# A decoder layer on 8 cores: the last three blocks of the gate's first weight loaded in single rows, two under way

## The chip, the cores and the metric

The kernel runs on the 8 cores of one Trainium2 chip. Each core computes 256 of the 2048 tokens (4 sequences of 512), with 256 tokens before them as its window, and no core talks to another. The metric is the device time of the slowest core in microseconds. One execution was also recorded by the profiler; views below are of its slowest core, core 4, unless another is named.

## The reference, cut to what is computed

One decoder layer in fp32: gated delta-rule attention, cross-attention to a context of 1601 tokens, and a feed-forward network, each with a residual and a layer norm. The change lies in the gate of the attention.

```python
paths = jnp.stack([fir_short(v), fir_middle(v), fir_long(v), delta_path, v], axis=3)      # 5 paths of 4 heads x 64

def _stats(t):                      # four numbers per token, head and path, each repeated 64 times
    m, v, a = mean(t), mean(t * t), mean(abs(t))
    nrm = sqrt(sum(t * t))
    s = concatenate([broadcast_to(x, t.shape) for x in (m, v, a, nrm)], -1)
    return s.reshape(t.shape[0], t.shape[1], -1)

stats_flat = concatenate([_stats(paths[..., p, :]) for p in range(5)], -1)                 # 5 x 1024 columns
gate_in = concatenate([hs, stats_flat], -1)
logits = gelu(gate_in @ gW1 + gb1) @ gW2 + gb2                                             # gW1: 5376 x 512
```

Since a statistic is repeated over 64 columns, the kernel needs the sum of the 64 rows of gW1 that it meets, and not the rows themselves.

## The kernel before

Everything is written out by hand: five queues (SyncE, GpSimd, ScalarE, VectorE, TensorE), each with its instructions in a fixed order and waits on semaphores between them. No scheduler and no planner stands behind it; the order of the text is the order of the queue.

The rows of gW1 that belong to path p are 1024 rows of 512 floats, 2 MB. `load_w1(queue, p)` brings them in with one transfer: partition i gets rows 8i to 8i+7, so 16 KB in one piece per partition. There are two slots of this size in the arena (`w1_raw`, `W1_SLOTS`); path p goes to slot p % 2. On GpSimd `sum_w1(p)` adds the eight rows up in 4 + 2 + 1 additions of 128x512 (`W1_ADDS` = 7, semaphore `w1_add`), into `w1_part`. On TensorE `sum_statistics(2)` multiplies a path's part by `expand` (line 817), which sums groups of eight partitions; it is called five times, for path 0 at about 47 us, path 1 at 49, path 2 at 81, path 3 at 85 and path 4 at 90 us of the profiled execution.

SyncE's queue sets when the loads go out. Paths 0 and 1 and the filter taps are issued in the first 8 us. Then it waits for `m2_mm` (a step of the triangular inverse on TensorE, line 839) and for path 0's additions, and issues paths 2 and 3, then gW2 (the 40 KB of the gate's second weight), waits for path 2's additions and issues path 4 into the slot that path 2 leaves. Behind that stand, on the same queue: `send_fir(sp, 0)` (line 287), which moves half of the filtered values into their place as soon as the filters (TensorE line 800) are done and copied out (`fir_act`, `fir_dve`); then the part of gW1 for the hidden states (`w1_x`, line 365), the output and cross-attention weights, the transposed context (line 376, after all 35 additions), and the feed-forward weights. The other half of the filtered values goes out from ScalarE's queue.

What waits for the filtered values is ScalarE's `sq_fir` (line 561) and VectorE's `fir_sum` (line 1363). Their sums end in the square root of line 568, and TensorE turns the statistics (line 1042) after it, ahead of the gate's multiplications.

In the stretch of the change, 40 to 76 us, TensorE works on the query projection, the last steps of the inverse (line 859), the windows of the filters (80x128 transposes, line 753, each group of four copied out by ScalarE, line 489), the filters (80x24 products, line 800), small products (line 889) and the products of the delta rule's parts (128x128, line 907). TensorE has about 4,000 instructions of its own, nearly all of them small.

Of the kernel before, what the change touches and what calls it, by code (L numbers as in the profile page):

```python
# [11 lines left out]
P = 128  # L12
CORES = 8
NB, L, D, H = 4, 512, 256, 4
# [21 lines left out]
NPATH = 5  # L36
DELTA, VALUE = 3, 4
NSTAT = 4
HF = 2 * D
HM = HF // P  # L40
ROWS = 8
W1_SLOTS = 2
W1_ADDS = 7
S_CTX = 1601
KV = [min(P, S_CTX - P * i) for i in range(-(-S_CTX // P))]
HID = 768
# [13 lines left out]
def sl(buf, p0, n, off, *dims):  # L60

    pitch = buf.ap[0][0]
    return bass.AP(buf.tensor, buf.offset + p0 * pitch + off, [[pitch, n]] + [[s, c] for s, c in dims])


def dr(x, off, *dims):

    return bass.AP(x.tensor, off, [[s, c] for s, c in dims])
# [9 lines left out]
def build(nc, a, out):  # L78
    with ExitStack() as ctx:
# [4 lines left out]
        def sem(name):  # L84
            return ctx.enter_context(nc.semaphore(name))
# [34 lines left out]
        def path(t, first, count):  # L120
# [50 lines left out]
        w1_raw = new(W1_SLOTS * ROWS * HF)  # L171
# [31 lines left out]
        trans_mm, trans_ready, chain_mm, state_ready = sem("trans_mm"), sem("trans_ready"), sem("chain_mm"), sem("state_ready")  # L203
        q_less_mm, q_less_ready, o_local_mm, o_mm, o_ready = (
            sem("q_less_mm"), sem("q_less_ready"), sem("o_local_mm"), sem("o_mm"), sem("o_ready"))
        w1_in = [sem(f"w1_in{i}") for i in range(NPATH)]
        w1_add, w1x_in, w2_in, w1s_mm, w1s_ready = (
            sem("w1_add"), sem("w1x_in"), sem("w2_in"), sem("w1s_mm"), sem("w1s_ready"))
        sq_ready, stat_sum, sqrt_st, st_mm, statsT_ready = (
# [80 lines left out]
        def load_w1(queue, p):  # L290

            s = p % W1_SLOTS
            queue.dma_start(sl(w1_raw, 0, P, s * ROWS * HF, (1, ROWS * HF)),
                            dr(a["gW1"], (D + p * ROWS * P) * HF, (ROWS * HF, P), (1, ROWS * HF))).then_inc(w1_in[p], 16)

        FIR_BANK = (3, 0, 2, 3)

        WIN_BANK = NWIN // CT // 2 * (4, 5) + NWIN // CT // 2 * (5, 3)
# [31 lines left out]
        def _(sp):  # L330
# [12 lines left out]
            def load_taps(ct):  # L343
# [6 lines left out]

            sp.wait_ge(m2_mm, 1)
            sp.wait_ge(w1_add, W1_ADDS)
            load_w1(sp, 2)
            sp.wait_ge(w1_add, 2 * W1_ADDS)
            load_w1(sp, 3)
            sp.dma_start(sl(w2_sb, 0, P, 0, (H * NPATH, HM), (1, H * NPATH)),
                         a["gW2"].rearrange("(m p) n -> p m n", p=P)).then_inc(w2_in, 16)
            sp.wait_ge(w1_add, 3 * W1_ADDS)
            load_w1(sp, 4)

            sp.wait_ge(fir_act, FGROUPS // 2)
            sp.wait_ge(fir_dve, FGROUPS // 2)
# [11 lines left out]

            sp.wait_ge(w1_add, W1_ADDS * NPATH)
            sp.dma_start(sl(ctx_t, 0, P, 0, (S_CTX, CT), (1, S_CTX)),
                         dr(a["ctxT"], 0, (S_CTX, P), (P * S_CTX, CT), (1, S_CTX))).then_inc(ctxt_in, 16)

            for i, (w, name) in enumerate(((w_g, "wgT"), (w_u, "wuT"), (w_d, "wdT"))):
                n = a[name].shape[1]  # L380
                sp.dma_start(sl(w, 0, P, 0, (n, CT * HID // n), (1, n)).bitcast(I32),
                             a[name].rearrange("(c p) n -> p c n", p=P)).then_inc(int_in[i], 16)
            n = S_CTX // P
# [9 lines left out]
        @block.gpsimd  # L393
        def _(pool):
            adds = [0]

            def sum_w1(p):

                s = p % W1_SLOTS
                pool.wait_ge(w1_in[p], 16)  # L400
                r0 = s * ROWS * HF
                for n in (4, 2, 1):
                    if adds[0]:
                        pool.wait_ge(w1_add, adds[0])
                    for i in range(n):
                        x = sl(w1_raw, 0, P, r0 + i * HF, (1, HF))
                        y = x if n > 1 else sl(w1_part, 0, P, p * HF, (1, HF))
                        pool.tensor_tensor(y, x, sl(w1_raw, 0, P, r0 + (n + i) * HF, (1, HF)), ALU.add).then_inc(w1_add, 1)  # L408
                    adds[0] += n

            pool.memset(scratch, 0.0).then_inc(made, 1)
            pool.memset(u_all, 0.0).then_inc(made, 1)
            pool.memset(st, 0.0).then_inc(made, 1)

            pool.wait_ge(s_par, 16)
            pool.wait_ge(s_const, 16)
            for k in range(CONV_K):
                pool.tensor_scalar(diag(k), ident, conv_w(3, CONV_K - 1 - k), None, ALU.mult).then_inc(made, 1)
            pool.tensor_tensor(eye2, consts[:, IDENT:IDENT + C], consts[:, IDENT + C:IDENT + 2 * C], ALU.add
                               ).then_inc(made, 1)  # L420

            sum_w1(0)
            sum_w1(1)

            pool.wait_ge(s_step, 3)
            for i in range(TW // 2):
                pool.wait_ge(k_kept, i + 1)
                pool.tensor_tensor(sl(vk, 0, P, uw_of(2 * i, 0, 1), (2 * DV, 2 * H), (1, DV)),
                                   sl(k_tok, 0, P, 2 * i * D, (DV, 2 * H), (1, DV)),
                                   sl(s2neg, 0, P, 2 * i * H, (1, 2 * H), (0, DV)), ALU.mult).then_inc(kb_ready, 1)  # L430
            for p in range(2, NPATH):
                sum_w1(p)
            pool.wait_ge(wo_in, 16)
            pool.tensor_scalar(w_o, w_o, par[:, NORM:NORM + 1], None, ALU.mult).then_inc(wo_scaled, 1)

            pool.wait_ge(bvo_ready, 1)
            pool.wait_ge(x1T_mm, TQ)
            x = sl(x1, 0, P, 0, (D, TQ), (1, D))
            pool.tensor_tensor(x, x, sl(b_vo, 0, P, 0, (0, TQ), (1, D)), ALU.add).then_inc(x1_bias, 1)  # L439
# [241 lines left out]
        def _(pe):  # L681
# [127 lines left out]
            def sum_statistics(count):  # L809
                for i in range(done_w1s[0], done_w1s[0] + count):  # L810
# [4 lines left out]
                    if half == 0:  # L815
                        pe.wait_ge(w1_add, W1_ADDS * (p + 1))
                    last = pe.matmul(bank(W1S_BANK, 0, P, half * D, (1, D)), sl(expand, 0, P, p * P, (1, P)),  # L817
# [884 lines left out]
```

## Time and profile before

| what | us |
|---|---|
| median of the runs | 178.79 (178.10 and 179.48) |
| the profiled execution | 174.51 |
| span of its slowest core (core 4) | 172.6 |
| spans of its eight cores | 163.8 to 172.6 |
| TensorE busy on core 4 | 147.3 (85%) |
| GpSimd busy on core 4 | 53.5 (31%) |

The span runs from the first instruction of a core to its last; 1.9 us of the profiled execution's 174.51 lie around it. "Granted clock" is the share of TensorE's full speed (2.4 GHz) that it was given in a stretch; 0.5 is the lower level, 1.2 GHz.

### The profile page before, as it was taken

What the parts mean: (1) busy time and instruction counts of PE and PEld (TensorE: products, weight loads), DVE (VectorE), ACT (ScalarE), POOL (GpSimd) and SP (SyncE); (2) the same over time, 40 slices, a digit from 0 to 9 for tenths busy, and PEclk for the clock granted to TensorE, in tenths of its full rate; (3) what the DMA queues carried; (4) which work ended last, traced back from release to release, by engine and by line L of the source; (5) the groups of instructions that cost most, each with busy time, mean ns of one, the idle gap of its engine ahead of it and who ended that gap; (6) DMA issues with size and microseconds to landing.
All of it is one profiled execution on the core that took longest, in us unless ns stands there. A gap on an engine that the chain in (4) does not pass through costs nothing.

```text
span 172.6 us, 4560 instructions; the slowest of 8 cores (163.8 to 172.6 us)
## 1 busy us (share of the span) xinstructions
PE 147.3 (85%) x2010; PEld 116.1 (67%) x2010; DVE 80.4 (47%) x208; ACT 69.0 (40%) x129; POOL 53.5 (31%) x51
## 2 busy tenths in 40 slices
PE   7799999498867797879998999669869999899990
PEld 5349655376754696768876888343445799899970
DVE  1069688745660552026595084481263406034333
ACT  3046034942534971100315674130176383144420
POOL 5061992992009999992030000000020000000000
PEclk9997599969996857699999999975999999999999
DMA  5999999602998076007899999300000000000001
GB/s 121 264 320 327 315 189 155 142 21 65 311 289 325 5 239 254 4 7 177 252 262 221 277 375 343 106 0 0 0 8 0 0 0 4 0 0 0 4 0 61
DMA packets 9986, 23.49 MB, mean 136 GB/s; under 512 B 1549, under 2 KB 7758, under 8 KB 9166
## 3 DMA queue, kind: packets, MB, share of 16 engines
q1 hardware_dynamic: 8574, 22.01, 43.4%
q10 hardware_dynamic: 1392, 1.18, 3.0%
q8 instruction: 16, 0.26, 0.7%
q14 instruction: 4, 0.03, 0.1%
HBM read 22.14 MB, written 0.26 MB: 130 GB/s over the span
## 4 chain that ended last, share of the span: by engine, by line
PE 79%; issue 7%; ACT 6%; DMA 4%; DVE 3%; SPq 0%; DVEq 0%
PE psum L1119 7%; PE psum L1141 7%; PE psum L1192 6%; PE psum L696 6%; PE psum L753 4%; PE psum L800 4%; PE psum L907 4%; DMA arena<-in_xT_dram 4%; PE psum L1200 3%; PE psum L685 3%; PE psum L817 3%; PE psum L1004 2%; PE psum L1064 2%; PE psum L767 2%; PE psum L725 2%
## 5 line engine op out<-in xcount | busy, mean ns | idle before, releaser
L408 POOL TENSOR_TENSOR arena<-arena 128x512 f32<-128x512 f32 x35 | 43.7, 1274 | 20.0 <-DMA arena<-in_gW_dram 18.9
L452 ACT ACT_TABLE_LOAD x12 | 15.4, 1283 | 2.5 <-issue 2.3
L1119 PE MATMUL psum<-arena 128*128 128x512 f32 (+1 forms) x32 | 15.0, 618 | 1.4 <-ACT arena L609 1.4
L696 PE MATMUL psum<-arena 128*128 128x512 f32 (+1 forms) x24 | 12.3, 653 | 1.0 <-DMA arena<-in_xT_dram 1.0
L685 PE MATMUL psum<-arena 128*128 128x256 f32 x42 | 12.0, 438 | 1.2 <-DVE arena L1206 1.2
L753 PE MATMUL psum<-arena 128*80 128x128 f32 x64 | 10.1, 307 | 3.4 <-issue 2.9
L439 POOL TENSOR_TENSOR arena<-arena 128x512 f32<-128x512 f32 x1 | 1.3, 1269 | 37.4 <-PE psum L1101 37.4
L1141 PE MATMUL psum<-arena 128*128 128x128 f32 (+1 forms) x104 | 12.2, 276 | 0.0
L1119 PEld LDWEIGHTS psum<-arena 128*128 128x128 f32 x32 | 6.6, 225 | 8.3 <-issue 6.5
L1141 PEld LDWEIGHTS psum<-arena 128*128 128x128 f32 (+1 forms) x104 | 11.8, 192 | 0.3 <-ACT arena L641 0.3
L489 ACT ACTIVATE arena<-psum 80x512 f32<-80x512 f32 x16 | 9.0, 603 | 6.7 <-PE psum L753 6.7
L753 PEld LDWEIGHTS psum<-arena 128*80 128x80 f32 x64 | 7.3, 130 | 5.9 <-issue 3.6
L685 PEld LDWEIGHTS psum<-arena 128*128 128x128 f32 x42 | 9.2, 224 | 2.8 <-DVE arena L1206 1.2
L1192 PE MATMUL psum<-arena 128*128 128x128 f32 x96 | 11.0, 275 | 0.0
L1192 PEld LDWEIGHTS psum<-arena 128*128 128x128 f32 x96 | 11.0, 192 | 0.1
L800 PE MATMUL psum<-arena 80*32 80x24 f32 x512 | 7.3, 209 | 3.0 <-issue 2.3
L1222 DVE SCALAR_TENSOR_TENSOR arena<-psum,arena 128x511 f32<-128x511 f32 (+2 forms) x9 | 6.6, 747 | 6.7 <-ACT arena L456 6.5
L800 PEld LDWEIGHTS psum<-arena 80*32 80x32 f32 x512 | 6.4, 130 | 4.5 <-issue 3.0
L696 PEld LDWEIGHTS psum<-arena 128*128 128x128 f32 x24 | 5.2, 238 | 5.4 <-issue 3.6
L604 ACT ACTIVATE arena<-arena 128x1 f32<-128x1 f32 x6 | 1.8, 294 | 13.2 <-DVE arena L1535 13.2
L907 PE MATMUL psum<-arena 128*128 128x128 f32 x32 | 7.0, 386 | 0.0
L1574 DVE TENSOR_REDUCE arena<-psum 128x1 f32<-128x512 f32 (+1 forms) x8 | 4.2, 568 | 5.1 <-PE psum L1119 5.1
(201 smaller groups left out, 257.5 us busy)
## 6 DMA issues: line engine op xcount, KB each, us to landing
arena<-in_gW_dram SPq DMA_DIRECT2D x5, 2048.0 KB, 13.2
arena<-in_taps_dram SPq DMA_DIRECT2D x2, 960.0 KB, 28.8
arena<-in_ctxT_dram SPq DMA_DIRECT2D x1, 1601.0 KB, 14.8
arena<-in_ctx_dram SPq DMA_DIRECT2D x1, 1536.0 KB
arena<-in_wgT_dram SPq DMA_DIRECT2D x1, 768.0 KB, 16.3
arena<-in_wuT_dram SPq DMA_DIRECT2D x1, 768.0 KB, 17.4
arena<-in_wdT_dram SPq DMA_DIRECT2D x1, 768.0 KB, 18.6
arena<-in_xT_dram SPq DMA_DIRECT2D x2, 256.0 KB, 5.7
```

Source lines behind the costliest of these rows:

```text
L408: pool.tensor_tensor(y, x, sl(w1_raw, 0, P, r0 + (n + i) * HF, (1, HF)), ALU.add).then_inc(w1_add, 1)
L452: act.activation(scratch[:, i:i + 1], scratch[:, 0:1], function)
L489: act.activation(sl(win, 0, WIN, ct * P * BLK + b * WPB, (BLK, P), (1, WPB)), bank(WIN_BANK[w], 0, WIN, 0, (1, P), (P, WPB)), ACT.Copy).th ...
L685: pe.matmul(bank(into, 0, P, 0, (1, 2 * P)), warm[:, 0:P], warm, start=True, stop=True, skip_group_check=True)
L696: last = pe.matmul(bank(PROJ_BANK[n], 0, P, 0, (1, size + before)), sl(w_in, 0, P, k * 3 * D + proj * D + ct * P, (1, P)), sl(xT, 0, P, k ...
L753: last = pe.transpose(bank(WIN_BANK[w], 0, WIN, i * P, (1, P)), sl(vT, 0, P, ct * W + first, (1, WIN)), ident)
L800: last = pe.matmul(bank(FIR_BANK[u], BLK * h, BLK, j * FB * NF, (1, FB * NF)), sl(win, 0, WIN, c * BLK, (1, BLK)), sl(taps, 0, WIN, c * FB ...
L907: last = pe.matmul(bank(4 + t, 0, P, h * 2 * DV, (1, 2 * DV)), sl(u_all, 0, P, (t * H + h) * P, (1, P)), sl(vk, 0, P, uw_of(t, h, 0), (1, ...
L1119: last = pe.matmul(bank(4 * t + c, 0, P, 0, (1, w)), sl(qk, 0, P, k * Q + t * P, (1, P)), sl(ctx_t, 0, P, k * S_CTX + off, (1, w)), start= ...
L1141: last = pe.matmul(bank(2 * t, 0, P, m * P, (1, P)), sl(ctx_n, 0, kv, g * D + m * P, (1, P)), sl(pT, 0, kv, g * Q + t * P, (1, P)), start= ...
L1192: last = pe.matmul(bank(FFN_BANK[n], 0, P, i * P, (1, P)), sl(w, 0, P, k * HID + m * P, (1, P)), sl(x2T, 0, P, k * Q + t * P, (1, P)), sta ...
L1222: dve.scalar_tensor_tensor(out=y, in0=bank(PROJ_BANK[n], 0, P, 0, (1, W - k)), scalar=conv_w(n, CONV_K - 1 - k), in1=y, op0=ALU.mult, op1= ...
```

## The change

Paths 0 and 1 (`WHOLE` = 2) are loaded as before. Paths 2, 3 and 4 are each loaded with eight transfers of 128x512 floats: 2 KB per partition, 256 KB in all. Their order is row 0, row 4, row 1, row 5, and so on, since the first additions add row i and row i + 4. Rows of the first half count on one semaphore (`w1_first_rows`), rows of the second half on another (`w1_last_rows`), and SyncE waits for the row before on the same semaphore ahead of each: at most two rows are on their way at a time. GpSimd's first four additions of such a path wait for their own two rows each, and no longer for the whole path. Nothing is computed otherwise; additions, their number and their order are the same.

```diff
+WHOLE = 2
-        w1_in = [sem(f"w1_in{i}") for i in range(NPATH)]
+        w1_in = [sem(f"w1_in{i}") for i in range(WHOLE)]
+
+        row_in = [sem("w1_first_rows"), sem("w1_last_rows")]
...
+        def rows_before(p):
+
+            return (p - WHOLE) * ROWS // 2
+
+        def load_w1_rows(queue, p):
+
+            s = p % W1_SLOTS
+            for i in range(ROWS // 2):
+                for half in range(2):
+                    r, before = i + half * ROWS // 2, rows_before(p) + i
+                    if before:
+                        queue.wait_ge(row_in[half], 16 * before)
+                    queue.dma_start(sl(w1_raw, 0, P, (s * ROWS + r) * HF, (1, HF)),
+                                    dr(a["gW1"], (D + p * ROWS * P + r) * HF, (ROWS * HF, P), (1, HF))).then_inc(row_in[half], 16)
...
             sp.wait_ge(m2_mm, 1)
             sp.wait_ge(w1_add, W1_ADDS)
-            load_w1(sp, 2)
+            load_w1_rows(sp, 2)
             sp.wait_ge(w1_add, 2 * W1_ADDS)
-            load_w1(sp, 3)
+            load_w1_rows(sp, 3)
             sp.dma_start(sl(w2_sb, 0, P, 0, (H * NPATH, HM), (1, H * NPATH)),
                          a["gW2"].rearrange("(m p) n -> p m n", p=P)).then_inc(w2_in, 16)
             sp.wait_ge(w1_add, 3 * W1_ADDS)
-            load_w1(sp, 4)
+            load_w1_rows(sp, 4)
...
-                pool.wait_ge(w1_in[p], 16)
+                if p < WHOLE:
+                    pool.wait_ge(w1_in[p], 16)
                 r0 = s * ROWS * HF
                 for n in (4, 2, 1):
                     if adds[0]:
                         pool.wait_ge(w1_add, adds[0])
                     for i in range(n):
+                        if p >= WHOLE and n == ROWS // 2:
+                            for half in range(2):
+                                pool.wait_ge(row_in[half], 16 * (rows_before(p) + i + 1))
```

On SyncE's queue (SP), from the filter taps to the context: the lines are those of each kernel, `in_gW_dram` is gW1 (and, as 128x4x20, gW2), and the 128x1x192 rows are `send_fir`. Before:

```order
8 L346 DMA arena<-in_taps_dram 80x3072 x2
9 L293 DMA arena<-in_gW_dram 128x4096 [waits w1_add,m2_mm]
10 L293 DMA arena<-in_gW_dram 128x4096 [waits w1_add]
11 L356 DMA arena<-in_gW_dram 128x4x20
12 L293 DMA arena<-in_gW_dram 128x4096 [waits w1_add]
13 L287 DMA arena<-arena 128x1x192 [waits fir_dve,fir_act]
```

With the change, the same place, cut where the pattern goes on (the last two rows of path 3, gW2, the first three of path 4 and its last one, `send_fir`):

```order
23 L311 DMA arena<-in_gW_dram 128x512 [waits w1_first_rows]
24 L311 DMA arena<-in_gW_dram 128x512 [waits w1_last_rows]
25 L374 DMA arena<-in_gW_dram 128x4x20
26 L311 DMA arena<-in_gW_dram 128x512 [waits w1_first_rows,w1_add]
27 L311 DMA arena<-in_gW_dram 128x512 [waits w1_last_rows]
...
33 L311 DMA arena<-in_gW_dram 128x512 [waits w1_last_rows]
34 L290 DMA arena<-arena 128x1x192 [waits fir_dve,fir_act]
```

Three issues have become 24, all but the first two of them with a wait for a row to land, and they stand ahead of `send_fir` and all that follows it.

On GpSimd (POOL), the additions of path 2, which follow two products for the keys (line 428 before). Before:

```order
24 L428 TENSOR_TENSOR arena<-arena 128x8x64 [waits k_kept]
25 L408 TENSOR_TENSOR arena<-arena 128x512 [waits w1_add,w1_in2]
26 L408 TENSOR_TENSOR arena<-arena 128x512 x3
27 L408 TENSOR_TENSOR arena<-arena 128x512 [waits w1_add]
28 L408 TENSOR_TENSOR arena<-arena 128x512
```

With the change:

```order
24 L450 TENSOR_TENSOR arena<-arena 128x8x64 [waits k_kept]
25 L430 TENSOR_TENSOR arena<-arena 128x512 [waits w1_last_rows,w1_first_rows,w1_add]
26 L430 TENSOR_TENSOR arena<-arena 128x512 [waits w1_last_rows,w1_first_rows] x3
27 L430 TENSOR_TENSOR arena<-arena 128x512 [waits w1_add]
28 L430 TENSOR_TENSOR arena<-arena 128x512
```

The order of the additions stays; each of the first four now has its own wait for two rows.

## Rows read from the trace of the kernel before

**Rows 1.** Span and mean granted TensorE clock of the two slowest cores.

```profile
core 3: 170.6 us, clock 0.915
core 4: 172.6 us, clock 0.911
```

**Rows 2.** Chain that ended last, core 4: start us, us, what.

```profile
42.50 1.45 issue
...
50.20 2.86 issue
...
59.62 0.53 issue
...
68.02 1.80 issue
...
76.42 1.47 issue
```

**Rows 3.** Windows of core 4: us, PE busy, granted clock, DMA share, GB/s.

```profile
50.20:53.05 2.85, 0.00 (x0) 0.99 1.00 397
53.05:56.40 3.35, 3.20 (x14) 0.50 0.72 268
...
59.80:66.60 6.80, 6.45 (x194) 0.50 0.74 267
```

**Rows 4.** DMA queues of core 4: packets, MB, share; 44 to 50.2 us, then 50.2 to 53.1.

```profile
q1 hardware_dynamic: 113, 1.72, 98.6%
...
q1 hardware_dynamic: 77, 1.13, 97.3%
q8 instruction: 1, 0.02, 2.0%
```

**Rows 5.** The chain's waits for instructions: two on core 0, then one on core 6.

```profile
46.94 2.86 issue
66.44 2.47 issue
...
63.98 0.63 issue
```

**Rows 6.** Timeline of SyncE's queue: start us, us, line, operation.

```profile
40.46 0.82 SPq L293 DMA_DIRECT2D arena<-in_gW_dram  x2
...
60.63 0.33 SPq L293 DMA_DIRECT2D arena<-in_gW_dram  x1
...
76.27 3.25 SPq L287 DMA_DIRECT2D arena<-arena  x4
```

**Rows 7.** DMA issues: KB each, us from issue to landing.

```profile
arena<-in_gW_dram SPq DMA_DIRECT2D x1, 512.0 KB, 6.6
...
arena<-in_Wk_dram ACTq DMA_DIRECT2D x1, 256.0 KB, 3.7
...
out_dram<-arena SPq DMA_DIRECT2D x2, 128.0 KB, 1.7
...
arena<-in_params_dram SPq DMA_DIRECT2D x1, 38.5 KB, 2.4
```

**Rows 8.** Windows of line 907 alone: us, PE busy, PEld busy, clock, DMA share, GB/s.

```profile
62.94:64.95 2.01, 2.01 (x8) 1.71 (x8) 0.50 0.95 399
...
73.05:74.37 1.32, 1.32 (x8) 1.13 (x8) 0.83 0.00 0
```

**Rows 9.** Timeline of core 4 from the filtered values to the turned statistics.

```profile
83.92 0.95 DVE L1363 TENSOR_REDUCE arena<-arena 128x12 f32<-128x768 f32 x1 [0.33 <-DMA arena<-arena]
...
90.36 1.03 PE L817 MATMUL psum<-arena 128*128 128x256 f32 x4
...
93.06 0.28 ACT L568 ACTIVATE arena<-arena 128x40 f32<-128x40 f32 x1 [1.04 <-DVE arena L1429]
...
94.77 0.38 PE L1042 MATMUL psum<-arena 128*128 128x128 f32 x2
```

**Rows 10.** Timeline of GpSimd: the additions of paths 2 to 4, 1.27 us each.

```profile
51.69 26.97 POOL L408 TENSOR_TENSOR arena<-arena 128x512 f32<-128x512 f32 x21 [11.72 <-DMA arena<-in_gW_dram]
```

## The prediction

> **What bounds the kernel now.** I read the spans of the cores first: core 4 sets the time [rows 1], and of the profiled execution's 174.51 us its span is 172.6. Then the chain that ended last. Nearly all of it is TensorE, so a transfer counts only where TensorE, or somebody it waits for, stands still for it. In the stretch of the change no instruction on the chain waits for gW1: path 2 to 4 are added up long before TensorE asks for them. The last addition ends at 51.69 + 26.97 = 78.66 us [rows 10], and the last call of `sum_statistics` is at 90.36 [rows 9]. So a shorter or longer wait of GpSimd is worth nothing by itself; there are 11.7 us of room.
>
> What the chain does show there are pieces called "issue": TensorE waits for nothing that is a semaphore. Five of them lie between 42 and 78 us, 1.45, 2.86, 0.53, 1.80 and 1.47 us [rows 2]. The queue table tells what they are. Instructions come by DMA too; queue 8 carries them in packets of about 0.02 MB [rows 4], and I take it to be TensorE's. From 44 to 50.2 us gW1 had 98.6% of the engines' time and not one instruction packet came through; in the next 2.9 us one did, beside 77 packets of gW1, and TensorE stood from 50.20 to 53.05 [rows 2, 4]. The same stretch by windows: no matmul at all, DMA share 1.00 at 397 GB/s, and then the granted clock is 0.50, the 1.2 GHz level, for the next window [rows 3]. So this wait is instructions queued behind 4 MB of weights. The piece at 68.02 comes as path 4's 2 MB ends (issued at 60.63 [rows 6]). The pieces at 42.50 and 76.42 have no bulk before them: 1.45 and 1.47 us is what a fetch costs in a dense run of small matmuls with free DMA engines. I read core 0 the same way: 2.86 at 46.94 and 2.47 at 66.44; core 6, whose path 4 had just landed, has only 0.63 for the latter [rows 5].
>
> **The change, part by part,** against core 4 of the profiled execution.
>
> 1. The wait at 50.20. With two rows under way an engine has at most 512 KB / 16 = 32 KB queued, where it had 256 KB (4 MB / 16). At the 397 GB/s of rows 3 that is 1.3 us ahead of an instruction packet instead of 10.6. The request must have been queued some time before 50.20, and a packet that is a few us earlier comes in time. I take -2.5 of the 2.86 us. Bounds: -2.86 and 0 (the fetch is late anyway, as at 42.50).
>
> 2. The wait at 68.02. It has the floor of a dense stretch; core 6 shows 0.63 for it without bulk [rows 5]. 1.80 - 0.63 = 1.17; rows are still passing, so I take -0.9. Bounds: -1.2 and 0.
>
> 3. New waits. Before, DMA was idle around 58 and 70 us; rows now run on through those fetches, each of which may wait up to 1.3 us more, in a dense run where it shows. Two such fetches with a third of that, +0.7. Bounds: 0 and +2.6.
>
> 4. The clock. It fell to 0.50 behind the wait of 2.86 us and again from 59.80 to 66.60 [rows 3]. What this costs is seen on line 907: eight instructions take 2.01 us at 0.50 and 1.32 at 0.83 [rows 8], while the tiny matmuls are bound by their number. Four such groups lie in the stretch. If one is run at the higher level instead: -0.5. Bounds: -2 and 0.
>
> 5. When SyncE is free again. This is the price. Rows go out in pairs, a pair each P us, where P is the time from a row's issue to its landing. The first pair is issued at 40.46 [rows 6], the twelfth at 40.46 + 11P, and `send_fir` stands behind it, some 0.8 us later for the two issues (0.41 each by the 0.82 for two [rows 6]). P is shown by no row. From below: a transfer of 128 KB lands in 1.7 us [rows 7]; another 128 KB at 397 GB/s adds 0.33, so 2.05. Params, read from HBM, 38.5 KB, takes 2.4 [rows 7]; 218 KB more make 2.9. From above: Wk, the same 256 KB, 3.7 [rows 7], but with two more weights on its queue and x on the other. (512 KB of gW1 in 6.6 us is the far end, a transfer queued behind others.) The other row of the pair uses the same engines for 0.66 us. 2.05 and 2.9 are for a row alone, 2.7 and 3.6 with the whole of that. I take P = 2.8, in the middle of the four. Then `send_fir` can go at 40.46 + 30.8 + 0.8 = 72.1 us. It went at 76.27 [rows 6], when the filters were done; with items 1 to 4 those are done at 76.27 - 3.2 = 73.1. So at 2.8 SyncE is in time, by 1.0 us, and the item costs 0; P = 2.9 is the point from which it costs anything. gW2's issue sits between paths 3 and 4, where SyncE waits for landings anyway: 0.
>
> 6. The additions. Path 4's last row lands at about 72.1 - 0.4 + 2.8 = 74.5, its last four additions end 4 x 1.27 = 5.1 later [rows 10], at 79.6; TensorE asks at about 87. 0. The context's load, behind the 35 additions, is issued at the place in the queue it had: 0. GpSimd's eight more waits per path are hidden by the same room.
>
> The Trainium skill has a rule that speaks against the change: "DMA: Bandwidth & Descriptors", section "Anatomy of one DMA — SWDGE (gpsimd) path", gives each transfer a fixed cost of about 2 us plus its bytes at 436 GB/s, and half of full efficiency only at some 860 KB. By it a row is an estimated 2.6 us, item 5 stays at 0, and the sum is the same; no row of before has such a transfer alone from HBM, and the nearest, 1.7 us for 128 KB and 2.4 us for 38.5 KB, lie on both sides of what the rule gives for them (2.3 and 2.1).
>
> Sum: -2.5 - 0.9 + 0.7 - 0.5 = -3.2 us on core 4, 172.6 to 169.4. Another core could then be the slowest: core 3 had 170.6 [rows 1] and by the same items loses about 2, to 168.6; core 4 stays ahead. I take 0.4 off because the slowest of eight cores moves less than any one of them. The profiled execution would go from 174.5 to 171.7, and the median of the runs, 178.79, by the same 2.8 to **176.0**. The runs stand 4 us above the profiled execution and I can't see where; I assume the difference stays.
>
> **The rivals.** A measurement of this kernel tells about 2%, 3.6 us, from no change.
>
> A. *Everything goes.* Items 1 and 2 in full (-2.86, -1.2), no new waits, the clock -1.5 and P at most 2.4, so that SyncE is never late: -5 us, 173.8. For it: core 0 had 2.86 and 2.47 [rows 5]. Against it: the floor of dense stretches, and rows that pass at every fetch.
>
> B. *The gain is partly given back at SyncE.* P between 2.9 and 3.3: the pair of issues ends between 73.2 and 77.6, and from 73.1 on each us holds `send_fir` back. VectorE starts `fir_sum` 0.33 us after it would be ready [rows 9], and the square root that it leads to ends at 93.34, 1.4 us before line 1042 turns the statistics [rows 9]; beyond that a late `send_fir` counts one for one. At P = 3.2: issues end at 76.5, as before, so the statistics come as before while TensorE waits for them, and only the 1.4 us are won: 177.5.
>
> C. *Nothing.* TensorE's fetches are as late behind 256 KB pieces as behind 16 KB runs of 2 MB, because rows are on their way all the time from 40 to 73 us and meet every fetch of the stretch: what item 1 gives, item 3 takes. 178.8. Against it: the queue is much shorter; for it: 1.45 us at 42.50 with no load.
>
> D. *Slower.* P = 3.7, as Wk. The last issues end at 40.46 + 40.7 + 0.8 = 82.0, `send_fir` goes 5.7 us later than at 76.27, and of that 1.4 is covered: +4.3, 183.1. The additions would end near 90 and meet `sum_statistics` too. The place is `fir_sum` on VectorE, and `keep_state` behind it in its queue, for which TensorE's `next_state` waits. It decides at 2% from P = 3.65 on. For it: all eight cores read HBM at once, and a row is small against its fixed time.
>
> **How the numbers follow.** Forecast (-1.8 to -3.6) 0.35, A 0.26, B 0.14, C 0.11, D 0.14. Faster by over 2% is A, 0.26; slower by over 2% is most of D, 0.13; within 2% the rest, 0.61. Leaving out half of D and the far end of A, a range that holds 8 in 10 goes from 172.5 (A with the whole clock term) to 181.5 (P near 3.55). Forecast, B and C alone span 175.2 to 179.0.
>
> **What would show it.** In the changed kernel's profile: no wait for instructions over 1 us between 44 and 53 us on the chain (item 1); the one near 68 under 1.2 (2); 24 issues on SyncE, 1.4 us from one to the next in the mean, the last before `send_fir`'s semaphores are there, so that `send_fir`'s wait is still for VectorE's copy of the filters (5); GpSimd's last addition before 82 us (6); fewer windows at clock 0.5 between 53 and 73 (4). I am wrong if SyncE waits for a row at the end of path 4 with the filters done, if instruction packets are late all the same, or if the early stages of the slowest core, which the change doesn't touch, move more than the sum.

## The result: slower by 3.5%

| | us |
|---|---|
| before, median of 10 runs | 177.96 |
| changed, median of 11 runs | 182.22 (180.29 to 183.18) |
| ratio, changed to before | 1.035, 95% interval 1.026 to 1.045 |
| the changed kernel's profiled execution | 183.58, slowest span 181.8 (core 4) |

The forecast of 176.0 and its range up to 181.5 were wrong; rival D, at 0.14, is what happened. Some executions of either kernel are in a slower state, with a lower granted clock on some cores; the medians are over all runs, the ratios and their intervals over the fast ones alone (so 1.035 is not 182.22/177.96), and since the changed kernel's profiled execution is a slow one, what is read from it below are intervals and waits that all eight cores show.

**The rows are slow.** The timeline of SyncE's queue, core 4, from the first row to the load behind the filtered values (start us, us, operation), against [rows 6]:

```profile
41.34 29.82 SPq L311 DMA_DIRECT2D arena<-in_gW_dram  x16
71.20 0.44 SPq L374 DMA_DIRECT2D arena<-in_gW_dram  x1
73.32 13.93 SPq L311 DMA_DIRECT2D arena<-in_gW_dram  x8
87.35 2.99 SPq L290 DMA_DIRECT2D arena<-arena  x4
90.38 0.59 SPq L383 DMA_DIRECT2D arena<-in_gW_dram  x1
```

Lines 311 are rows, 374 is gW2, 290 is `send_fir` and 383 `w1_x`. From the first row to `send_fir` are 46.0 us, where the prediction had 11 x 2.8 + 0.8 = 31.6. The DMA list gives the reason in one row, KB each and median us from issue to landing, against [rows 7]:

```profile
arena<-in_gW_dram SPq DMA_DIRECT2D x24, 256.0 KB, 4.0
```

P is 4.0 and not 2.8; the eight cores lie between 3.7 and 4.0.

**Everything behind the rows is late.** ScalarE has nothing to do with the rows and issues its half of the filtered values when the filters are done, at 72.64; SyncE's half goes out 14.7 us later:

```profile
72.64 2.93 ACTq L290 DMA_DIRECT2D arena<-arena  x4
```

The waits by engine, core 4, show who pays: ScalarE for the landed values (10.3 us before), VectorE for the same (0.33 before [rows 9]), TensorE for VectorE's copy of a state, which stands behind `fir_sum` in VectorE's queue; SyncE's own wait is for rows (the numbers are us in total, times, longest).

```profile
ACT arena L583 <- DMA arena<-arena: 24.2, 1, 24.2
...
DVE arena L1385 <- DMA arena<-arena: 9.2, 1, 9.2
...
PE psum L1008 <- DVE arena L1436: 7.8, 1, 7.8
...
SPq L311 <- DMA arena<-in_gW_dram: 34.6, 20, 4.0
```

The chain that ended last now runs through the rows from 41 to 87 us, two of them after each other below, then SyncE's issues, the filtered values, VectorE and TensorE. Before it was nearly all TensorE there [rows 2].

```profile
80.59 3.00 DMA arena<-in_gW_dram
83.61 3.30 DMA arena<-in_gW_dram
...
89.31 3.75 DMA arena<-arena
93.08 0.04 DVE arena L1385
...
93.95 0.29 DVE arena L1436
...
94.29 0.69 PE psum L1008 x8
```

**The gain was there, and larger than forecast.** The wait of 2.86 us at 50.20 [rows 2] has gone. The queue table of the changed kernel from 44 to 50.2 us, against [rows 4], has two instruction packets where there was none, beside 31.9% of weights instead of 98.6%:

```profile
q1 hardware_dynamic: 353, 0.63, 31.9%
q8 instruction: 2, 0.03, 2.2%
```

In windows of core 4 (us, PE busy, granted clock, DMA share, GB/s, as in [rows 3]): the stretch in which TensorE stood still has 2.35 us of matmuls, and the one after it is at clock 1.00 and not 0.50. The half clock from 59.80 on stayed.

```profile
53.05:56.40 3.35, 2.92 (x152) 1.00 0.49 139
59.80:66.60 6.80, 5.60 (x143) 0.50 0.36 99
50.20:53.05 2.85, 2.35 (x18) 1.00 0.90 149
```

A measure for each core that leaves out what lies before and behind: from SyncE's first issue of path 2 to ScalarE's issue of its half of the filtered values ("the filters"), and from the same start to SyncE's half ("SyncE"). Both come from the timelines of the two queues on each core.

| kernel | filters, mean of 8 cores (range), us | SyncE, mean (range), us |
|---|---|---|
| before | 36.5 (34.0 to 38.0) | 36.5 |
| changed | 30.5 (29.0 to 32.6) | 44.9 (43.1 to 46.6) |

TensorE is 6.0 us faster through the stretch, and SyncE 14.4 us later than it. Of the 6.0 us, TensorE stood idle for 3.3 less (2.9 us in the mean of the cores, where it was 6.2); the other 2.7 are busy time, which went down while the granted clock of the stretch went from 0.73 to 0.80 in the mean (0.80 to 0.84 in e3, e6 and e7, which have the same loads; 0.78 in e4, which has those of before). On core 4 by itself the clock of the stretch did not rise (0.81 before, 0.74 with the change), and its idle time fell by 5.2 us. Against before the balance is +8.3 us for `send_fir`, less the 1.4 us of room at the statistics [rows 9]: +6.9, where 3.5% of 178 is 6.2.

### The profile page after: what moved, and what is told of

Its sections match the earlier page's. It is cut to its first block, busy times and chain, and to the rows that moved or that the text cites. A ratio compares the mean times of both kernels' runs of the same rounds, so it can differ in the third digit from the quotient of the medians.

```text
span 181.8 us, 4592 instructions; the slowest of 8 cores (175.9 to 181.8 us)
## 1 busy us (share of the span) xinstructions
PE 153.4 (84%) x2010; PEld 122.2 (67%) x2010; DVE 79.4 (44%) x208; ACT 68.5 (38%) x129; POOL 54.0 (30%) x51
## 4 chain that ended last, share of the span: by engine, by line
PE 50%; DMA 31%; DVE 9%; ACT 3%; issue 3%; SPq 2%; DVEq 0%
DMA arena<-in_gW_dram 25%; PE psum L1163 7%; PE psum L1141 6%; PE psum L1214 6%; DMA arena<-in_xT_dram 4%; PE psum L718 3%; PE psum L1222 3%; PE psum L707 3%; PE psum L1026 2%; DMA arena<-arena 2%; PE psum L1086 2%; DVE psum L1302 2%; DVE arena L1299 2%; PE psum L839 2%; PE psum L1150 2%
## 5 line engine op out<-in xcount | busy, mean ns | idle before, releaser
L430 POOL TENSOR_TENSOR arena<-arena 128x512 f32<-128x512 f32 x35 | 44.2, 1276 | 37.0 <-DMA arena<-in_gW_dram 36.1
L707 PE MATMUL psum<-arena 128*128 128x256 f32 x42 | 12.6, 455 | 1.2 <-DVE arena L1228 1.2
L461 POOL TENSOR_TENSOR arena<-arena 128x512 f32<-128x512 f32 x1 | 1.3, 1268 | 35.9 <-PE psum L1123 35.9
L707 PEld LDWEIGHTS psum<-arena 128*128 128x128 f32 x42 | 9.5, 230 | 2.8 <-DVE arena L1228 1.2
L1141 PEld LDWEIGHTS psum<-arena 128*128 128x128 f32 x32 | 6.1, 207 | 7.8 <-issue 5.9
L1008 PE MATMUL psum<-arena 64*64 64x64 f32 x48 | 4.6, 319 | 7.9 <-DVE arena L1436 7.8
L1214 PE MATMUL psum<-arena 128*128 128x128 f32 x96 | 11.0, 275 | 0.0
L1214 PEld LDWEIGHTS psum<-arena 128*128 128x128 f32 x96 | 11.0, 192 | 0.1
L583 ACT ACTIVATE arena<-arena 128x1536 f32<-128x1536 f32 x1 | 1.5, 1493 | 24.2 <-DMA arena<-arena 24.2
L718 PEld LDWEIGHTS psum<-arena 128*128 128x128 f32 x24 | 5.9, 268 | 6.0 <-issue 3.3
L1008 PEld LDWEIGHTS psum<-arena 64*64 64x64 f32 x48 | 3.6, 214 | 8.8 <-DVE arena L1436 7.9
L775 PE MATMUL psum<-arena 128*80 128x128 f32 x64 | 8.6, 277 | 0.8 <-ACT arena L511 0.8
L775 PEld LDWEIGHTS psum<-arena 128*80 128x80 f32 x64 | 6.6, 119 | 2.8 <-ACT arena L511 1.5
## 6 DMA issues: line engine op xcount, KB each, us to landing
arena<-in_ctxT_dram SPq DMA_DIRECT2D x1, 1601.0 KB, 10.7
arena<-in_wdT_dram SPq DMA_DIRECT2D x1, 768.0 KB, 16.4
```

Source lines behind the costliest of these rows:

```text
L707: pe.matmul(bank(into, 0, P, 0, (1, 2 * P)), warm[:, 0:P], warm, start=True, stop=True, skip_group_check=True)
L718: last = pe.matmul(bank(PROJ_BANK[n], 0, P, 0, (1, size + before)), sl(w_in, 0, P, k * 3 * D + proj * D + ct * P, (1, P)), sl(xT, 0, P, k ...
L775: last = pe.transpose(bank(WIN_BANK[w], 0, WIN, i * P, (1, P)), sl(vT, 0, P, ct * W + first, (1, WIN)), ident)
L1008: last = pe.matmul(bank(i, p0, DV, at + ct * DV, (1, DV)), sl(m_t, p0, DV, ((n - 1) * CT + ct) * DV, (1, DV)), sl(state(n), p0, DV, ct * D ...
L1141: last = pe.matmul(bank(4 * t + c, 0, P, 0, (1, w)), sl(qk, 0, P, k * Q + t * P, (1, P)), sl(ctx_t, 0, P, k * S_CTX + off, (1, w)), start= ...
L1214: last = pe.matmul(bank(FFN_BANK[n], 0, P, i * P, (1, P)), sl(w, 0, P, k * HID + m * P, (1, P)), sl(x2T, 0, P, k * Q + t * P, (1, P)), sta ...
```

## Experiments

Every ratio is to the kernel before, run beside it on the same chip, with its 95% interval. "Landing" is the median time from issue to landing, in us, of the rows (256 KB each) on the slowest core. "Filters" and "SyncE" are the two measures above, in us; where they are equal, `send_fir` waited for the filters and not for rows.

| run | what | us, median | ratio | landing | filters | SyncE |
|---|---|---|---|---|---|---|
| e2 | one row under way | 209.2 | 1.191 (1.175 to 1.207) | 3.0 | 28.0 | 71.4 |
| changed | two | 182.2 | 1.035 (1.026 to 1.045) | 4.0 | 30.5 | 44.9 |
| e9 | three | 173.3 | 0.993 (0.988 to 0.999) | 4.4 | 31.4 | 33.3 |
| e1 | four | 172.9 | 0.984 (0.974 to 0.994) | 4.8 | 35.4 | 35.4 |
| e10 | four, again | 173.0 | 0.994 (0.988 to 0.999) | 5.1 | 34.7 | 34.7 |
| e11 | four, rows packed in HBM | 172.6 | 0.991 (0.986 to 0.997) | 4.4 | 33.3 | 33.3 |
| e8 | only path 4 in rows, two | 175.6 | 0.987 (0.979 to 0.995) | 3.8 | 34.2 | 34.2 |
| e12 | no loads of paths 2 to 4 | 167.5 | 0.961 (0.953 to 0.970) | | 27.2 | 27.2 |

### e1, e2, e9: how many rows are under way

The edit, cut to its core, gives each row under way its own semaphore; DEPTH is 1, 3 or 4.

```diff
+        def row_turn(p, i, half):
+
+            n = (p - WHOLE) * ROWS + 2 * i + half
+            return row_in[n % DEPTH], n // DEPTH
...
-                    r, before = i + half * ROWS // 2, rows_before(p) + i
+                    r = i + half * ROWS // 2
+                    landed, before = row_turn(p, i, half)
                     if before:
-                        queue.wait_ge(row_in[half], 16 * before)
+                        queue.wait_ge(landed, 16 * before)
```

Expected of four:

> The 24 rows of paths 2 to 4 with four under way, each with a semaphore of its own, instead of two. Theory 1 (a row's time is mostly fixed, so the chain of rows on SyncE is bound by how few are under way; it holds back send_fir): from the first row to send_fir's issue on SyncE falls from 46.0 us to 24 to 32 us, send_fir waits for the filters again, and the time goes below the kernel before: 172 to 177 us. Rival (the rows are bound by what HBM or the engines deliver in 2 KB pieces): the same 44 to 46 us and 181 to 183 us. A rival between them (half fixed, half shared): 34 to 40 us, 176 to 180 us.

Expected of one:

> One row under way at a time, to measure a row alone. Theory 1: a row alone lands 3.2 to 4.0 us after its issue, little sooner than with two under way (4.0 us), so 24 of them take 77 to 96 us, send_fir goes out 31 to 50 us later than in the changed kernel and the time is 205 to 235 us. Rival (two rows share a rate): a row alone lands in 2.1 to 2.5 us, the 24 take 50 to 60 us, and the time is 186 to 197 us.

Measured: 172.9 and 209.2 us. With four the 16 rows of paths 2 and 3 are issued in 17.17 us on core 0, where two under way took 29.39 (29.82 on core 4), and SyncE then stands and waits for the filters:

```profile
36.32 17.17 SPq L314 DMA_DIRECT2D arena<-in_gW_dram  x16
...
54.46 10.05 SPq L314 DMA_DIRECT2D arena<-in_gW_dram  x8
71.24 3.30 SPq L291 DMA_DIRECT2D arena<-arena  x4
```

With one under way, on core 2, each row takes 3.1 us from one issue to the next, `send_fir` goes out at 113.68 and TensorE waits 39.6 us for VectorE (below, the timeline, then the DMA list):

```profile
38.95 50.13 SPq L314 DMA_DIRECT2D arena<-in_gW_dram  x16
...
91.73 21.85 SPq L314 DMA_DIRECT2D arena<-in_gW_dram  x8
113.68 2.90 SPq L291 DMA_DIRECT2D arena<-arena  x4
```

```profile
arena<-in_gW_dram SPq DMA_DIRECT2D x24, 256.0 KB, 3.0
```

Both answers of theory 1 were met in kind, and both times lie in its ranges. Of its details, the rows of e1 are all issued 28.2 us after the first on core 0, in the 24 to 32 expected, but `send_fir` then waits for the filters until 34.9; and in e2 it goes out 26.6 us later than in the changed kernel in the mean of the cores, and not 31 to 50. Even alone a row needs 3.0 us (the expectation's 3.2 was a little high); the second under way adds 1.0, and two more add 0.8 together. So the bytes per us grow with the number. From the times above, an estimate of the time from one group of rows to the next: 256 KB in 3.1 us with one under way, 512 KB in (29.82 - 0.8)/7 = 4.1 with two, 1024 KB in (17.17 - 4 x 0.41)/3 = 5.2 with four. The weights are slow because few are asked for at a time. And late rows are paid one for one: from two to one under way `send_fir` moves by 26.6 us and the median by 27.0. The additions behind the rows move with it, so this price is that of the rows, by whichever of the two it is paid.

> Three rows under way, between the changed kernel (two, 182.2 us) and the run with four (172.9). By the landing times so far (2.95 us for one under way, 3.9 for two, 4.9 for four) a row should land in 4.4 us, so 24 rows take 35 to 37 us and SyncE is free at 73 to 76 us, 1 to 4 us after the filters. Theory 1 (send_fir's delay counts one for one beyond the statistics' room): 173 to 177 us. Rival (two rows under way are slow for a reason of their own, such as the order in which the halves wait): 179 us and more, or no different from four.

Measured: 173.3 us, ratio 0.993 (0.988 to 0.999), landing 4.4 as foreseen, SyncE free 1.9 us after the filters in the mean. Theory 1 holds and two under way have no reason of their own. One to two and two to three under way each bring much, three to four nothing that shows.

```profile
arena<-in_gW_dram SPq DMA_DIRECT2D x24, 256.0 KB, 4.4
```

> The run with four rows under way again, to narrow its interval. It gave a ratio of 0.984 (0.974 to 0.994) to the kernel before. I expect 0.975 to 0.995; if it is a chance result of four executions, the ratio comes out at 0.995 to 1.01.

Measured: 0.994 (0.988 to 0.999), 12 executions. Four rows under way are faster than whole paths, but by 0.6 to 1.6% in the two measurements, which is less than the 2% that the prediction took for a change that can be told. The intervals of three and four overlap.

### e3 and e4: send_fir and w1_x moved off the rows' queue

```diff
-            send_fir(sp, 0)
-
-            sp.dma_start(sl(w1_x, 0, P, 0, (HF, CT), (1, HF)), a["gW1"][0:D, :].rearrange("(c p) n -> p c n", p=P)
-                         ).then_inc(w1x_in, 16)
...
+            send_fir(act, 0)
             send_fir(act, 1)
+            load_w1x(act)
```

> The changed kernel (two rows under way), but send_fir(0) and the load of w1_x are issued by ScalarE, beside send_fir(1), and not behind the rows on SyncE. Theory 1: with nothing urgent behind the rows the statistics no longer wait for them; what is late next is path 4's last addition, at about 97 us of the span, which sum_statistics needs, so only part comes back: 177 to 180 us, ScalarE waits for the filtered values under 12 us instead of 24. Rival (the rows themselves slow everything, by their traffic or by the additions, wherever send_fir stands): 181 to 183 us.

Measured: 182.8 us, ratio 1.042 (1.028 to 1.057). Nothing came back, where 2 to 5 us were expected and the rival had 181 to 183; the reason that theory 1 gave for the rest of the loss, the additions, is what the trace shows. VectorE started on the filtered values at 78.82 on core 6, where the changed kernel's core 4 had 93.08, and ScalarE waited 15.5 us for them and not 24.2, but TensorE then waited 10.7 us for path 4's additions:

```profile
PE psum L843 <- POOL arena L432: 10.7, 1, 10.7
```

The chain of this run goes through the rows, then GpSimd's last additions, then `sum_statistics`:

```profile
83.48 6.57 DMA arena<-in_gW_dram
90.18 1.28 POOL arena L432
91.52 2.50 POOL arena L432 x2
94.09 1.27 POOL arena L432
95.41 2.09 PE psum L843 x4
97.52 0.61 ACT arena L592
```

In the changed kernel the last addition ends at 97.35 (below), and TensorE asks for it at 100.80. So the slow rows bound the stage twice: the last addition has 3.5 us of room on core 4 and 5.0 in the mean of the cores, and taking `send_fir` away brings it up. TensorE does reach this last `sum_statistics` 3.1 us sooner (55.6 us after path 2's first issue in the mean of the cores, 58.7 in the changed kernel). But in e3 it comes straight out of a wait of 4.1 to 11.6 us and finds half the clock. From its start to the end of the turned statistics are 8.1 us in the mean, where the changed kernel has 4.8 on every core, and that takes back the 3.1. (The changed kernel has its own half clock behind its wait for VectorE, but ahead of this instruction.) The same instruction in the changed kernel, core 4, and in e3, core 6; then e3's window from it to the turned statistics (us, PE busy, PEld, VectorE, ScalarE, GpSimd, clock, DMA share, GB/s):

```profile
92.15 5.20 POOL L430 TENSOR_TENSOR arena<-arena 128x512 f32<-128x512 f32 x4 [3.50 <-DMA arena<-in_gW_dram]
...
100.80 1.03 PE L839 MATMUL psum<-arena 128*128 128x256 f32 x4
```

```profile
95.41 2.07 PE L843 MATMUL psum<-arena 128*128 128x256 f32 x4 [10.68 <-POOL arena L432]
...
95.40:103.70 8.30, 7.61 (x18) 5.53 (x19) 0.00 (x0) 2.25 (x4) 1.50 (x1) 0.50 0.71 209
```

> Control: the kernel before with the same two issues moved to ScalarE's queue and all of gW1 in whole paths. Theory 1: SyncE was free in time there, so the move costs or gives nothing beyond the issue time on ScalarE: within 1.5 us of the kernel before. Rival (the move is a gain or a loss of its own, which would spoil the reading of the run with rows): more than 2 us either way.

Measured: 186.1 us, ratio 1.061 (1.050 to 1.072): the rival. The move itself costs, since what was first in one queue is now one of two queues beside each other. `w1_x`, 512 KB, landed 6.6 us after its issue behind `send_fir` on SyncE [rows 7]; on ScalarE's queue it shares the engines with the weights and the context that SyncE issues from 75.82 us on, and takes 14.3 (12.7 to 15.7 by core); the gate's multiplications on TensorE (line 1008) wait for it. The filtered values take 6.6 us, against 4.6 in e3. Below, core 7:

```profile
arena<-arena ACTq DMA_DIRECT2D x8, 96.0 KB, 6.6
...
arena<-in_gW_dram ACTq DMA_DIRECT2D x1, 512.0 KB, 14.3
```

```profile
81.78 14.29 DMA arena<-in_gW_dram
96.12 5.49 PE psum L1008 x12
```

So the control isn't neutral, but its loss isn't e3's: there SyncE still has rows to send when `w1_x` goes out, and `w1_x` lands in 5.0 to 7.0 us on the eight cores, as before. What e3 shows is the second bound, and that `send_fir` on time is worth nothing while the additions are late. No run here brings the additions forward alone; e1 and e9 bring both, and size the two together.

### e5: the same bytes under way in half as many transfers

```diff
-                for half in range(2):
-                    r, before = i + half * ROWS // 2, rows_before(p) + i
-                    if before:
-                        queue.wait_ge(row_in[half], 16 * before)
...
+                n = rows_before(p) + i
+                if n >= 2:
+                    queue.wait_ge(row_in[n % 2], 16 * (n // 2))
+                queue.dma_start(sl(w1_raw, 0, P, (s * ROWS + i) * HF, (ROWS // 2 * HF, 2), (1, HF)),
+                                dr(a["gW1"], (D + p * ROWS * P + i) * HF, (ROWS * HF, P), (ROWS // 2 * HF, 2), (1, HF))
+                                ).then_inc(row_in[n % 2], 16)
```

> Rows i and i + 4 in one transfer of 512 KB (2 KB pieces as before), two such transfers under way: as many bytes under way as in the run with four rows, in half as many transfers. Theory 1 (what sets the pace is the bytes under way, against a nearly fixed time to land, and not the number of transfers): from the first issue to the last landing as with four rows, send_fir waits for the filters again, 171 to 175 us. Rival (each transfer has its own price on the queue, so fewer are faster still; or a transfer of 512 KB takes as long as two of 256 KB one behind the other, 8 us): 169 to 171 us, or 180 us and more.

Measured: 177.0 us, ratio 1.005 (0.996 to 1.013), between the two answers. SyncE was in time again, so bytes under way do set the pace in the main: the issues of the first eight transfers take 17.0 to 21.8 us by core, 21.78 on core 2 (four rows under way: 17.1 to 19.4; two rows: 27.6 to 29.8).

```profile
37.50 21.78 SPq L310 DMA_DIRECT2D arena<-in_gW_dram  x8
...
60.60 10.38 SPq L310 DMA_DIRECT2D arena<-in_gW_dram  x4
77.10 3.25 SPq L290 DMA_DIRECT2D arena<-arena  x4
```

On that core TensorE waits 8.5 us for instructions, in three pieces at the filters, and `send_fir` waits for the filters until 77.10:

```profile
PE psum L822 <- issue: 8.5, 3, 3.7
```

This core is not the rule: the others have 1.4 to 4.9 us there, e1 has 7.6 on its core 2 and 2.3 to 5.1 on the others, and the filters are done after 34.8 us in the mean, as with four rows (35.4 and 34.7). What e5 loses against four rows lies behind the filters: the turned statistics end 57.1 us after path 2's first issue, against 54.4 in e1 and 53.7 in e10. Of this some 1.2 us are a longer wait for instructions at line 955 (1.5 to 4.1 us by core; 0.9 to 1.6 at the same place in e1). The cause of the rest stays open.

### e6: rows, but the additions wait for the whole path

```diff
-                        if p >= WHOLE and n == ROWS // 2:
+                        if p >= WHOLE and n == ROWS // 2 and i == 0:
                             for half in range(2):
-                                pool.wait_ge(row_in[half], 16 * (rows_before(p) + i + 1))
+                                pool.wait_ge(row_in[half], 16 * rows_before(p + 1))
```

> The changed kernel with only its first half: rows two under way, but GpSimd's first addition of a path waits for all eight rows of it. Theory 1: rows on SyncE set send_fir's time as before, and the additions have slack for path 2 and 3; for path 4 they now end 3.8 us later (three of the first four additions come behind the last landing), past the place where TensorE asks for them, so 183 to 187 us against 182.2. Rival (the row by row additions are what costs, by their waits or by a busier GpSimd): faster than the changed kernel, under 181 us.

Measured: 182.8 us in 4 runs (180.3 to 193.1), ratio 1.017 (1.003 to 1.031), an interval that overlaps the changed kernel's. The ratio rests on two of the four, 180.3 and 181.5, so the times alone don't rule out the rival's "under 181". The trace does: nobody waits for these additions in the changed kernel or here. The additions of path 4 end at 94.7 us on core 4 and TensorE's last `sum_statistics` is at 97.41. In the mean of the cores they end 2.9 us later than in the changed kernel (56.6 against 53.7 us after path 2's first issue), and 1.8 of its 5.0 us of room are left, so my 183 was too high. The second half of the change is worth nothing that these runs show; the loss is in the loads.

```profile
85.84 8.90 POOL L430 TENSOR_TENSOR arena<-arena 128x512 f32<-128x512 f32 x7 [6.16 <-DMA arena<-in_gW_dram]
```

```profile
97.41 1.03 PE L839 MATMUL psum<-arena 128*128 128x256 f32 x4
```

### e7 and e11: rows in one piece in HBM

The weight is laid out so that row r of the 128 partitions of a path is 256 KB in one piece.

```diff
-  dr(a["gW1"], (D + p * ROWS * P + r) * HF, (ROWS * HF, P), (1, HF))
+  dr(a["gW1"], (D + (p * ROWS + r) * P) * HF, (HF, P), (1, HF))
```

> The changed kernel, two rows under way, with gW1 laid out in HBM so that a row of the 128 partitions is one piece of 256 KB and not 128 pieces 16 KB apart. What lands in SBUF is the same. Theory 1 (a row's 4 us is latency and sharing, not the pitch): median to landing stays at 3.8 to 4.0 us, time 181 to 184 us. Rival (the pitch of 16 KB makes HBM slow): under 3.2 us to landing, send_fir out by 78 us, time under 177 us.

Measured: 179.9 us, ratio 1.016 (1.010 to 1.022), landing 3.4 to 4.2 us by core, 3.8 in the mean. The time is 1 us below theory 1's range, and the rival's 3.2 us isn't there. The ratio lies below the changed kernel's 1.035 (1.026 to 1.045), and the rows' chain to `send_fir` is 42.7 us in the mean of the cores against 44.9, which is 0.2 us a pair: the pitch has a small part in a row's time, and the main part is something else.

> Four rows under way, and a row in one piece of 256 KB in HBM. With two under way the packed rows gave 179.9 against 182.2 us. Theory 1 (with four under way SyncE is in time, so a row that lands sooner is worth nothing more): the same as four rows unpacked, within 1 us. Rival (the pieces 16 KB apart also slow the instructions' fetch and the weights behind): 1.5 us or more below it.

Measured: 172.6 us, ratio 0.991 (0.986 to 0.997), against 0.994 unpacked: the same, as theory 1 had it, though a row lands in 4.4 and not 5.1 us.

### e8: only the last path in rows

`WHOLE` = 4; paths 2 and 3 go out with `load_w1`.

> Paths 2 and 3 whole, as before, only path 4 in rows, two under way. Theory 1: the four pairs start at 55 to 60 us and take 4 x 4.1 = 16.4, so SyncE is free at 71 to 76 us, about when the filters are done: send_fir is late by 0 to 2 us, the wait for instructions behind paths 2 and 3 is back: 174 to 179 us, within 2% of the kernel before. Rival (rows cost in proportion to their number wherever they stand): a third of the changed kernel's loss at least, 178 us and more with send_fir in time.

Measured: 175.6 us, ratio 0.987 (0.979 to 0.995). On core 2 the eight issues take 11.7 us, less than the 16.4 I gave them since the first pair goes out at once and the last need not land, and SyncE is in time:

```profile
56.69 11.68 SPq L311 DMA_DIRECT2D arena<-in_gW_dram  x8
74.78 3.30 SPq L290 DMA_DIRECT2D arena<-arena  x4
```

The wait behind paths 2 and 3 is back where it was, 3.4 us on this core. The rival is out: rows don't cost by their number. They cost when their chain ends after the filters, for which `send_fir` behind them waits anyway.

```profile
PE psum L775 <- issue: 3.4, 1, 3.4
```

### e12: the ceiling

The loads of paths 2 to 4 and the waits for them are left out; GpSimd adds the rows of paths 0 and 1 again, so the gate sees other weights and the output is not the layer's.

> Ceiling: the loads of paths 2 to 4 and the waits for them are left out, so GpSimd adds up the rows of paths 0 and 1 again and the gate's result is that of other weights; all other work and its order are unchanged. Theory 1 (what the change could gain is TensorE's waits for instructions behind those 6 MB, and the clock after them): 169 to 173 us, no wait for instructions over 1.5 us between 44 and 70 us. Rival (those waits are not the weights' doing): 175 us and more, with the same waits at the same places.

Measured: 167.5 us, ratio 0.961 (0.953 to 0.970), a little below what was expected; the stretch to the filters takes 27.2 us in the mean and not 36.5. Between 44 and 66 us no wait for instructions is left on the slowest core's chain (core 5); at 66 there is one of 1.97 without any of these weights passing.

```profile
66.00 1.97 issue
```

So the weights of these three paths cost TensorE 9.3 us of this stretch by being moved beside it: its idle time falls from 6.2 to 1.7 us in the mean of the cores, and the rest is busy time at a granted clock of 0.88 and not 0.73. (Path 2's start is here gW2's issue, which stands behind the same waits on SyncE.) One row under way gives back 8.5 of the 9.3, two 6.0, three 5.1, four 1.1 to 1.8 (3.3 packed), whole paths none.

## Why the prediction was wrong, step by step

- **What bounds the kernel** held: instructions behind bulk loads. The changed kernel and e12 show it.
- **Items 1 and 2** (the waits at 50.20 and 68.02) held. The first went in full. At the filters' line the wait of 1.80 has become one of 0.69, -1.1 where -0.9 was taken.
- **Item 3** (new waits, +0.7) held in kind: the wait behind the filters is 2.0 us in the mean of the cores and was 1.1. But e12 has 1.8 there with no rows, so it is not shown that the rows' passing makes it. The item's own product, 2 x 1.3/3, is 0.9 and not 0.7.
- **Item 4** (the clock, -0.5) was forecast for core 4 and did not come there as a whole: the window behind the wait is at 1.00, but others fell, and the stretch went from 0.81 to 0.74 on this core, which has the lowest clock of the eight in this execution. In the mean of eight cores it came and was larger, 0.73 to 0.80, with 2.7 us less busy time.
- **Items 1 to 4 together** were sized at -3.2 us; measured -6.0 in the mean of eight cores, -4.5 on core 4 (35.8 to 31.3). I had capped what could come back at the two waits of core 4's chain and half a microsecond of clock; e12 shows that the bulk costs the stretch 9.3 us in all.
- **Item 5 failed**, and it decided: "I take P = 2.8, in the middle of the four." P is 4.0, so the cost taken as 0 is 8.3 us for `send_fir`, and the first of the prediction's own signs of being wrong came: SyncE waits for rows at the end of path 4 with the filters done 14.7 us before. Of my bounds the low one, 2.05, was built on a store of 128 KB to HBM, the other on a load of 38.5 KB from it; with the rate its sum is 2.4 + 0.56 = 2.96 for a row alone, which I wrote as 2.9, and e2 has 3.0. So this bound was right, and stood already at the 2.9 from which the item costs anything. The store was no model for a load. And the second row was given at most 0.66 us, its share of the engines at 397 GB/s; it costs 1.0. What I called the upper end, 3.7 for Wk under other transfers, was the nearest row, and still too low. With P = 4.0 my own sum gives 40.46 + 44 + 0.8 = 85.3 for `send_fir`, 9.0 late, and the time 178.8 + 9.0 - 1.4 = 186.4: +7.6 us, against the 6.2 of the measured ratio; the means over the cores above come nearer (+6.9), so core 4 of one execution overstates it.
- **The Trainium skill's rule** ("DMA: Bandwidth & Descriptors", section "Anatomy of one DMA — SWDGE (gpsimd) path", about 2 us fixed plus bytes at 436 GB/s; a fit for transfers on the SWDGE path) gives an estimated 2.6 us for a row; e2 measured 3.0 alone, on a queue that the profile calls `hardware_dynamic`, and with two under way 4.0. The measurement decides. I had let an estimate for a transfer by itself stand beside my value for two at a time on eight cores, which is another case.
- **Rival D** named the place (`fir_sum` on VectorE, `keep_state` behind it, `next_state` on TensorE), its price (one for one beyond 1.4 us) and the additions behind it. The place and the additions were found; the price agrees with the balance (+6.9 against 6.2), but no run parts it from that of the additions. That its 183.1 lies near the 182.2 measured is in part luck: it has P = 3.7 and not the 4.0 with which the same sum gives 186.4. Its chance of 0.14 was the mistake, and that follows from P alone.
- **Item 6** (additions done at 79.6, cost 0) had its time wrong for the same reason: they end at 97.35. They still cost nothing beside `send_fir`, but e3 shows them as the next bound.
- **The slowest core** and the difference of 4 us between the runs and the profiled execution played no part.

What stays open: why a second row adds 1.0 us and the third and fourth so little, and what the 3.0 us of a lone row are made of. e7 gives the pitch in HBM a small part; no run takes the rest apart.

## What to carry to other kernels

A chain of small transfers in which each waits for an earlier one is a timer on its queue: count its links, multiply by the landing time measured for as many under way, and look at what stands behind it. When bulk loads delay a busy engine's instructions, cut the bytes under way only as far as the queue's deadline allows; here two rows missed it, three met it nearly, and the optimum was flat from three to four. Don't take a landing time from a store, or from the best row that the trace happens to have.

## What the runs showed of the hardware

- Landing of a 256 KB load in pieces of 2 KB, eight cores at once (medians by core): 2.9 to 3.0 us with one under way (e2), 3.7 to 4.0 with two (the changed kernel), 4.3 to 4.7 with three (e9), 4.5 to 5.2 with four (e1, e10).
- Loads of 6 MB beside TensorE cost it 9.3 us of a stretch of 36.5 in this kernel, whose TensorE instructions are nearly all small (e12), though it waits for none of the data.
- After a wait of 4.1 to 11.6 us for GpSimd, TensorE ran four matmuls in 2.08 us, at half the clock; the same four took 1.03 us where other matmuls ran right ahead of them (e3 and the changed kernel, every core).
- Moving a 512 KB load from SyncE's queue, where it stood ahead of the bulk, to ScalarE's, beside the same bulk, took its landing from 5.0 to 7.3 us by core to 12.7 to 15.7 (e4). With rows still going out on SyncE it took 5.0 to 7.0 there (e3).
